# Expert stage of an attention and mixture-of-experts block: register loads for 24 tiles at a time instead of 8

**Profiler page.** How to read it: one execution, slowest core, us unless ns; L and a number is a source line. 1 busy time by engine, 2 the same in 40 slices (tenths; PEclk the granted TensorE clock), 3 DMA queues, 4 the chain that set the end, 5 groups by cost and what they waited for, 6 DMA issues and landing times. The chain is left out here.

```text
span 763.4 us, 13121 instructions
## 1 busy us (share of the span) xinstructions
PE 638.2 (84%) x3436; PEld 403.7 (53%) x3436; DVE 546.8 (72%) x1162; ACT 530.2 (69%) x1410; POOL 449.1 (59%) x473
## 2 busy tenths in 40 slices
PE   5697999999999999999995510299999999997597
PEld 3243545455444545455452310188888898886243
DVE  5679799878898789888898440277777787775044
ACT  4656898989898889889894310067777787775066
POOL 4052445876977868678687675037666776677100
PEclk9898999999999999999997755589999999999699
DMA  7533652554345533565346011313333232331593
GB/s 261 145 84 83 152 160 74 140 140 108 97 115 140 141 79 102 140 149 120 93 106 152 29 56 42 112 34 89 96 95 96 83 98 89 98 90 41 175 363 124
DMA packets 60402, 87.55 MB, mean 115 GB/s; under 512 B 9946, under 2 KB 30085, under 8 KB 60332
## 3 DMA queue, kind: packets, MB, share of 16 engines
q1 hardware_dynamic: 51500, 69.78, 34.0%
q0 software_dynamic: 8704, 16.93, 7.6%
q10 hardware_dynamic: 128, 0.02, 0.0%
HBM read 25.70 MB, written 24.29 MB: 65 GB/s over the span
## 5 line engine op out<-in xcount | busy, mean ns | idle before, releaser
L828 POOL TENSOR_TENSOR Sv<-Sv,qs 128x512 f32<-128x512 f32 x128 | 158.4, 1269 | 77.0 <-DVE Sv L413 76.9
L1223 POOL DMA_INDIRECT expert_results<-yw,G x144 | 143.0, 993 | 95.3 <-ACT yw L1197 48.5
L836 POOL DMA_INDIRECT routed_rows<-tr,slot x128 | 125.2, 978 | 59.6 <-issue 35.6
L413 DVE TENSOR_TENSOR_SCAN Sv<-bank,kv 128x512 f32<-128x512 f32 x128 | 146.0, 1201 | 1.4
L289 PE MATMUL bank<-Sv,red 128*128 128x512 f32 x256 | 130.9, 618 | 9.5 <-POOL Sv L828 8.9
L1071 PE MATMUL bank<-w,hid 128*128 x576 | 87.6, 288 | 0.0
L1181 ACT ACTIVATE thi<-bank,ns 128x256 f16<-128x256 f32 x72 | 34.2, 475 | 70.4 <-PE bank L1035 69.9
L1045 PE MATMUL bank<-thi,w1hi 128*128 128x256 f16 x288 | 79.8, 277 | 0.0
L1046 PE MATMUL bank<-thi,w1lo 128*128 128x256 f16 x288 | 79.7, 277 | 0.0
L1047 PE MATMUL bank<-tlo,w1hi 128*128 128x256 f16 x288 | 79.7, 277 | 0.0
L232 PE MATMUL bank<-xhi,wchi 128*128 128x512 f16 x192 | 75.4, 393 | 1.4 <-DVE xlo L425 1.4
(11 more groups left out here) (210 smaller groups left out, 1298.5 us busy)
## 6 DMA issues: line engine op xcount, KB each, us to landing
kv<-vw SPq DMA_DIRECT2D x128, 256.0 KB, 5.6
G<-routed_rows SPq DMA_DIRECT2D x72, 130.0 KB
Y<-expert_results SPq DMA_DIRECT2D x16, 512.0 KB, 10.6
tr<-tr SPq DMA_DIRECT2D x16, 256.0 KB, 2.6
out_dram<-X SPq DMA_DIRECT2D x16, 256.0 KB, 2.0
expert_results<-yw,G POOLq DMA_INDIRECT x144, 2.3
routed_rows<-pad SPq DMA_DIRECT2D x16, 130.0 KB, 2.9
w<-in_L_ffn_mlp_w_dram SPq DMA_DIRECT2D x1, 2048.0 KB, 16.9
```

What stands on the lines that cost most here:

```text
L413: dve.tensor_tensor_scan(Sv[:, v], B_D[:], kv[:, v], 0.0, ALU.mult, ALU.add).then_inc(s_scan, 1)
L828: pool.tensor_tensor(Sv[:, v], Sv[:, v], qs[:, b % 2], ALU.mult).then_inc(s_qS, 1)
L836: pool.indirect_dma_start(rows, bass.IndirectOffsetOnAxis(ap=slot[:, g % 2, h * C + c, k:k + 1], axis=0), tr[:, r, c, k, :], None).then_in ...
L1223: pool.indirect_dma_start(results, bass.IndirectOffsetOnAxis(ap=G[:, t % DEPTH, h, P + 1:W].bitcast(I32), axis=0), yw[:, t % RING, h], Non ...
```

**Timings so far.**

| | us |
|---|---|
| median of three runs (763.1 to 767.08) | 763.62 |
| the profiled execution's own time | 765.18 |
| its span in the profile | 763.4 |
| TensorE busy, of the span | 638.2 (84%) |
| VectorE, ScalarE, GpSimd busy | 546.8, 530.2, 449.1 |
| first and last transpose of a gathered tile begin at | 491.3 and 693.8 |

**Reference program.**

```python
def _swiglu(h):
    x_glu = jnp.minimum(h[..., ::2], LIMIT)
    x_lin = jnp.clip(h[..., 1::2], -LIMIT, LIMIT)
    return x_glu * jax.nn.sigmoid(ALPHA * x_glu) * (x_lin + 1.0)

def _moe(t, gate_w, gate_b, mlp1_w, mlp1_b, mlp2_w, mlp2_b):
    logits = t @ gate_w + gate_b
    top_v, top_i = jax.lax.top_k(logits, K)          # K = 2 of 8 experts
    probs = jax.nn.softmax(top_v, axis=-1)
    ...
    def body(acc, ew):
        w1, b1, w2, b2, we = ew
        h = _swiglu(t @ w1 + b1)
        y = h @ w2 + b2
        return (acc + we[:, None] * y, None)

x = x + _layernorm(_L0_attn_ref(_layernorm(x), ...))
x = x + _layernorm(_L0_ffn_ref(_layernorm(x), ...))
```

**Patch.**

`GROUP` becomes 24. Both uses of it follow: SyncE loads 24 addresses ahead of tiles 0, 24 and 48 (line 1016), and TensorE loads 24 expert numbers ahead of the work of tiles 0, 24 and 48 (line 1086), where before each loaded eight values ahead of every eighth tile. The ring `G`, of depth 8, stays as it is.

```diff
             RING = 4
-            GROUP = 8
+            GROUP = 24
             DEPTH = 8
```

**After the run.** New time over old: 1.0351, so slower.

| | before | after |
|---|---|---|
| median, us | 764.67 (4 runs, 763.1 to 767.08) | 791.0 (4 runs, 790.66 to 794.25) |
| span in the profile, us | 763.4 | 789.0 |
| ratio to before, 95% interval | | 1.0351 (1.031 to 1.0392) |
| last transpose of a gathered tile begins at, us | 693.8 | 719.7 |

The change makes the kernel slower by 26.3 us. In the profiled execution the part ahead of the expert stage ended 1.9 us earlier than in the one before (the first VectorE instruction of the stage begins at 474.0 us instead of 475.9). From there to the last transpose of a tile it took 245.7 us instead of 217.9, so the stage itself lost 27.8 us.

The account below looks back on a forecast made before the run. The tensor engine was taken to set the expert stage's pace, so pauses of its instruction stream cost their full length. Terms 4.6 + 0.7 + 4.6 + 6 gave about +16 us, 779 us, range 771 to 786.

Parts of the forecast that it names:

- the term for SyncE's two later batches: SyncE's address batches after the first delay gathers and starve TensorE, estimated 3 us for each of two, so +6 us.
- a ring without slack or a falling clock: Upper end of the range, 786 us: gather ring with no slack, or granted clock falling in the longer pauses.
- first gather later: SyncE's first batch of 24 addresses stands ahead of the first gather, in the wait of 8.7 us: +4.6 us.
- first batch of TensorE: TensorE's first load of expert numbers, 2.5 us of idle before, grows by +4.6 us with 24 values.
- its later batches: TensorE's two later batches: 2 x (1.41 + 4.6) = 12.0 us of idle against 11.3 before, so +0.7 us.
- later gathers late: Gathers held up by SyncE's two later batches starve TensorE, 3 us each: +6 us.
- Per-value cost and start: Register work of 0.29 us per value makes a batch of 24 about 4.6 us longer, also at each queue's first batch.
- Slack in the ring of gathered tiles: Hardly a tile of lead: SyncE batches of about 7.5 us starve TensorE 3 us each, the rest left to slack.
- The clock: TensorE's granted clock might fall in the longer pauses; named only as a reason for the range's end of 786 us.
- The strongest way to the other side: Register work hidden behind queued matmuls and gathers: six pauses of 1.41 us go, about 755 us; faster was given 0.05.

**Why the prediction was wrong.**

The forecast was 779 us, 771 to 786, slower; measured were 791.0. Direction and mechanism held; the term for SyncE's two later batches was 2.9 us too small, and half clock after the long pauses, worth 10 us, had no term. The range's end of 786 took a ring without slack or a falling clock, one or the other; both came.

**Main cause.** The kernel became 26.3 us slower because each of the longer batches stops its queue past the work that is there to cover it, and because TensorE runs at half clock for about a tile after each long stop. A batch is the load of tile addresses (on SyncE, which gathers the tiles into a ring of eight) or of expert numbers (on TensorE, ahead of its matmuls) into registers, with a check of each value. It costs in proportion to the values in it, and its queue does nothing else meanwhile. Loading takes about 0.06 us for each value (0.30 us for four, 0.53 for eight, 1.48 for 24 by the medians on SyncE) and hardly anything fixed; the register steps that check each value against its bounds take another 0.25 to 0.29. So larger batches save almost nothing in all, while each grows from under 3 to about 8 us, past what the queued work and the gather ring can cover. The runs show it from both sides: with batches of 24 but no check the kernel took 748.6 us, 0.9804 of the time before, against 1.0351 with the check; with batches of four and the check it took 749.7 us.

The terms, by TensorE's waits before and after:

| term | forecast, us | measured, us |
|---|---|---|
| first gather later | +4.6 | 13.7 - 8.7 = +5.0 |
| first batch of TensorE | +4.6 | 8.1 - 2.5 = +5.6 |
| its later batches | +0.7 | 10.1 - 11.3 = -1.2 |
| later gathers late | +6 | 23.7 - 13.7 = +10.0 |
| half clock after the pauses | none | +10.0 |
| sum | +15.9 | +29.4 |

The measured terms exceed by 1.6 us the 27.8 us that the stage lost, from its first VectorE instruction to the last transpose of a tile. Most of this lies in the tiles around pauses: by the starts of the transposes they took, beside the pauses themselves and against 2.64 us a tile, 2.3 us more before the change and, without the four slow tiles, 1.0 us more after it.

- **Per-value cost and start: right, slightly short.** The forecast took 16 x 0.29 us of steps for the longer batch and left the load as it was. The load grew by 1.0 us on TensorE (0.78 to 1.81 us in the first batch), and that is what the first batch cost beyond the forecast (5.6 against 4.6).
- **TensorE's later batches: near.** The forecast was two pauses of 6.0 us for eight of 1.41; they took 5.05 on average.
- **Slack in the ring of gathered tiles: wrong by 2.9 us.** The forecast gave each of SyncE's two later batches 3 us of TensorE's time and left the rest to slack. TensorE waited for a gather for 3.96 and 4.92 us, at tiles 24 and 48. The reading that the ring had hardly a tile of lead was right, and should have carried the whole 4.6 us. With SyncE's batches alone at 24 (10.7 us slower than before the change) the waits at these two tiles were still 9.2 us. A third wait, of 1.16 us at tile 66, follows no batch of SyncE. GpSimd had paused for 2.16 us ahead of a scatter at 694.8 us, and SyncE then waited up to 4.3 us for results to land before it could refill the ring. The kernel before has the same pause, ahead of 668.6 us, without such a wait, but its TensorE paused there for 1.46 us by itself; with batches of 24 on TensorE only, a gather wait of 1.43 us followed the same pause. That the missing pause of TensorE uncovers this wait is argued from these times; no run changed the scatter.
- **The clock: this is the step that failed.** A granted clock that falls in the longer pauses stood in the range, as a reason for 786, and had no term in the sum. After each of four pauses of 4 to 5 us the granted clock was half for about one tile, which took 5.3, 5.1, 5.2 and 5.0 us instead of 2.64: 20.6 - 10.6 = +10.0 us, the largest miss. The profile before had the sign of it: half clock in the idle time ahead of the first tile and until about 500 us (0.50, the third number from the end of the rows below), full clock across pauses of up to 1.75 us.

```profile
486.00:490.00 4.00, 0.00 (x0) 0.00 (x0) 0.00 (x0) 0.00 (x0) 0.00 (x0) 0.50 0.01 2
495.00:500.00 5.00, 5.00 (x25) 3.69 (x24) 2.68 (x6) 2.32 (x6) 0.00 (x0) 0.50 0.00 0
```
Either half of the change alone shows it: with batches of 24 on SyncE only, the clock was 0.55 after a pause of 4.7 us; on TensorE only, 0.50 after one of 6.8. How much of the time is the clock's is read from the traces; no run held the clock up during the pauses.

- **The strongest way to the other side, about 755 us with the register work hidden, did not come for 24 values.** With batches of four and the check, whose register work does run hidden after the first, the kernel took 749.7 us.

The Trainium skill, "TensorE: Matmul & The Clock Gate", Part 1, says that TensorE's clock is half as the default and that activity releases it; the trace agrees, with 0.52 and 0.51 in the stretches that follow a pause and 1.00 in those after.

**What to carry to other kernels.**

Before making a batch larger to amortize it, split its cost into a fixed and a per-item part from the instructions on the queue itself; here nearly all was per item, and what decided was whether one batch fits behind the work already queued. Pauses of different queues that feed one engine add up when they fall one after the other, and a pause long enough to lower TensorE's clock costs more than its length: here about 2.5 us for the tile that followed at half speed. A check per loaded value is worth looking at where the instruction stream sets the pace: without it 24 at a time took 16.1 us less than the kernel before. Batches of four kept the check and took 15.0 us less.

**What the runs showed of the hardware.**

A register load from on-chip memory took 0.30 us for four values and 0.53 for eight (medians), and 1.42 to 1.57 for 24, on SyncE: nearly proportional, as four more values add 0.23 us, which leaves less than 0.1 us that does not depend on the count. The Trainium skill, "DMA: Bandwidth & Descriptors", Latency and other measured facts, states a floor of about 600 ns for a `tensor_load`; the load of four here is half of that, so the measurement decides.

The slow tile after one pause can hide the next: with batches of 24 on SyncE only, TensorE's own batches of eight at tiles 24 and 48 left no idle time; the first ran from 566.6 to 569.5 us, within the tile that ran at half clock from 565.1 to 570.2 us after the late gather.
